# Neighbour gathers with an index bound, and gather buffers zeroed ahead by the SyncE queue

### Which function is being tuned?

```python
# x: (8, 1024, 128) f32, adj: (8, 1024, 1024) int32, S = 25
h = jnp.maximum(_layernorm(x), 0.0)
mask = adj != 0
scores = jnp.where(mask, -jnp.arange(N), -inf)
vals, idx = jax.lax.top_k(scores, S)          # the 25 lowest-numbered neighbours
valid = vals > -inf
feats = where(valid[..., None], h[idx], -inf)
agg = feats.max(axis=2)
agg = where((mask.sum(-1) <= S)[..., None], jnp.maximum(agg, 0.0), agg)
x = x + relu(concatenate([h, agg], -1) @ W + b)
# then x = x + L1(norm(x), adj); x = x + L2(norm(x), adj); x = x + L3(norm(x), adj)
```

### What does the change do?

A missing neighbour now gets the index 1,024, the gather is given an upper bound of 1,023 on the index and told that a higher one is no error, and the row of such an index isn't moved. So a buffer has to hold zeros beforehand: SyncE's queue copies a block of 128 x 3200 zeros from HBM into the buffer after each reduction, and GpSimd waits for that copy (`cleared`) and no longer for `reduced`. The first zeros of the three buffers come from ScalarE. The 128 zero rows of `h0_rows` are gone. The plain DMA that ends a sparse tile now writes one column block of 512 bytes a row, and counts for all that are left.

```diff
-        h0_rows = [nc.dram_tensor(f"h0_rows{q}", [N + P, C], F32, kind="Internal").ap() for q in range(2)]
-        blank = nc.dram_tensor("blank", [P, 2 * PAIRS * C], F32, kind="Internal").ap()
+        h0_rows = [nc.dram_tensor(f"h0_rows{q}", [N, C], F32, kind="Internal").ap() for q in range(2)]
+        blank = nc.dram_tensor("blank", [P, SAMPLES * C], F32, kind="Internal").ap()
...
+            def clear_slot(g, t):
+
+                sp.wait_ge(reduced, 8 * g + (-1, 0, -2, 1, 2, 3, 4, 5)[t])
+                sp.sem_inc(sp_turn, 1)
+                sp.dma_start(gath[:, t % GSLOTS, :], blank[:, :]).then_inc(cleared[t % GSLOTS], 16)
+
             load_x0(0, 0)
             load_adj(0, 0, first=True)
             load_adj(0, 1, first=True)
+            sp.wait_ge(cleared[0], 16)
+            sp.dma_start(blank[:, :], gath[:, 0, :]).then_inc(blank_stored, 16)
             store_h0(0, 0)
-            sp.wait_ge(consts_ready, 3)
-            for q in range(2):
-                sp.dma_start(h0_rows[q][N:N + P, :], gath[:, GSLOTS - 1, 0:C]).then_inc(zero_stored, 16)
-            sp.dma_start(blank[:, :], gath[:, GSLOTS - 1, 0:2 * PAIRS * C]).then_inc(zero_stored, 16)
+            sp.wait_ge(blank_stored, 16)
             load_adj(0, 2)
...
                 if ahead >= 1:
-                    for t in range(5, T):
-                        load_adj(g + 1, t)
+                    load_adj(g + 1, 5)
+                    load_adj(g + 1, 6)
+                    clear_slot(g + 1, 3)
+                    load_adj(g + 1, 7)
+                    clear_slot(g + 1, 4)
+                    clear_slot(g + 1, 5)
                 if ahead >= 2:
                     load_adj(g + 2, 0)
-                    sp.wait_ge(reduced, 8 * g + 8)
-                    sp.sem_inc(sp_turn, 1)
+                if ahead >= 1:
+                    clear_slot(g + 1, 6)
+                if ahead >= 2:
                     store_h0(g + 2, q)
                     load_adj(g + 2, 1)
+                if ahead >= 1:
+                    clear_slot(g + 1, 7)
+                if ahead >= 2:
                     load_adj(g + 2, 2)
+                    clear_slot(g + 2, 2)
+                    clear_slot(g + 2, 0)
                     load_adj(g + 2, 3)
                     load_adj(g + 2, 4)
+                    clear_slot(g + 2, 1)
...
-            nc.gpsimd.memset(gath[:, GSLOTS - 1, 0:2 * PAIRS * C], 0.0)
             nc.gpsimd.tensor_copy(ident_bf[:, :], ident[:, :]).then_inc(consts_ready, 1)
-            pool.wait_ge(zero_stored, 48)
...
                     in_offset=bass.IndirectOffsetOnAxis(ap=idx[:, t, s:s + 1], axis=0),
+                    bounds_check=N - 1, oob_is_err=False,
                 ).then_inc(gathered[t % GSLOTS], 16)
...
-                    if not (first and t < GSLOTS):
-
-                        pool.wait_ge(reduced, 8 * g + (-1, 0, -2, 1, 2, 3, 4, 5)[t])
+                    pool.wait_ge(cleared[t % GSLOTS], 16 * ((3, 3, 2)[t % GSLOTS] * g + t // GSLOTS + 1))
...
-                            nc.gpsimd.dma_start(gath[:, t % GSLOTS, (ALWAYS + 2 * k) * C:SAMPLES * C],
-                                                blank[:, 0:2 * (PAIRS - k) * C]).then_inc(done, 32 * (PAIRS - k))
+                            nc.gpsimd.dma_start(gath[:, t % GSLOTS, (ALWAYS + 2 * k) * C:(ALWAYS + 2 * k + 1) * C],
+                                                blank[:, 0:C]).then_inc(done, 32 * (PAIRS - k))
...
+            for slot in range(GSLOTS):
+                nc.scalar.memzero(gath[:, slot, :]).then_inc(cleared[slot], 16)
             copy_kinds(0, 0, 0)
...
-                    V.scalar_tensor_tensor(out=idx[:, t, :], in0=top[:, t, :], scalar=none_key[:, 0:1], in1=key_top[:, :],
-                                           op0=ALU.max, op1=ALU.subtract, reverse1=True).then_inc(idx_ready, 1)
+                    V.tensor_scalar(idx[:, t, :], top[:, t, :], -1.0, float(N), ALU.mult, ALU.add).then_inc(idx_ready, 1)
```

More of the change, by code:

```diff
@@ L59, in gnn_stack @@
         ones_bf = sb("ones_bf", [P, P], BF16)
-        none_key = sb("none_key", [P, 1], F32)
-        key_top = sb("key_top", [P, 8 * ROUNDS], F32)
         countdown = sb("countdown", [P, N], F16)
@@ L137, in gnn_stack @@
         score_w_sb = sem("score_w_sb")
-        zero_stored = sem("zero_stored")
+        blank_stored = sem("blank_stored")
+        cleared = [sem(f"cleared{i}") for i in range(GSLOTS)]
         sp_turn = sem("sp_turn")
@@ L260, in _ @@
             load_x(0, 0)
-            for t in range(3, T):
+            for t in range(3, 6):
                 load_adj(0, t)
+            clear_slot(0, 3)
+            load_adj(0, 6)
+            clear_slot(0, 4)
+            load_adj(0, 7)
+            clear_slot(0, 5)
             load_x0(1, 1)
             load_adj(1, 0)
+            clear_slot(0, 6)
+            clear_slot(0, 7)
             store_h0(1, 1)
@@ L267, in _ @@
             load_adj(1, 2)
+            clear_slot(1, 2)
             load_adj(1, 3)
+            clear_slot(1, 0)
             load_adj(1, 4)
+            clear_slot(1, 1)
             load_x(1, 1)
@@ L305, in _ @@
         def _(pool):
-            nc.gpsimd.iota(none_key[:, :], pattern=[[0, 1]], base=P, channel_multiplier=-1,
-                           allow_small_or_imprecise_dtypes=True)
-            nc.gpsimd.memset(key_top[:, :], float(N + P))
             nc.gpsimd.memset(ones_h[:, :], 1.0)
@@ L311, in _ @@
             nc.gpsimd.memset(ones_bf[:, :], 1.0)
-            nc.gpsimd.iota(countdown[:, :], pattern=[[-1, N]], base=N + P, channel_multiplier=0,
+            nc.gpsimd.iota(countdown[:, :], pattern=[[-1, N]], base=N, channel_multiplier=0,
                            allow_small_or_imprecise_dtypes=True)
@@ L326, in gather_slot, with gather @@
                     in_offset=bass.IndirectOffsetOnAxis(ap=idx[:, t, s:s + 1], axis=0),
+                    bounds_check=N - 1, oob_is_err=False,
                 ).then_inc(gathered[t % GSLOTS], 16)
-            def gather(g, q, first=False):
+            def gather(g, q):
                 pool.wait_ge(h0_stored, 16 * g + 16)
@@ L351, in gather @@
                         with pool.If(pairs == k):
-                            nc.gpsimd.dma_start(gath[:, t % GSLOTS, (ALWAYS + 2 * k) * C:SAMPLES * C],
-                                                blank[:, 0:2 * (PAIRS - k) * C]).then_inc(done, 32 * (PAIRS - k))
-            gather(0, 0, first=True)
+                            nc.gpsimd.dma_start(gath[:, t % GSLOTS, (ALWAYS + 2 * k) * C:(ALWAYS + 2 * k + 1) * C],
+                                                blank[:, 0:C]).then_inc(done, 32 * (PAIRS - k))
+            gather(0, 0)
             with pool.Fori(0, (B - 2) // 2) as pair:
```

### What does the profiler show before the change?

One profiled execution on the slowest core, in us unless ns is written; L12 is line 12 of the kernel. 1 busy time (PEld: TensorE's weight loads), 2 busy tenths in 40 slices (PEclk: granted clock), 3 DMA queues, 4 the chain that ended last, 5 costly groups with the idle time before them and its releaser, 6 DMA issues.

```text
span 2111.6 us, 18271 instructions
## 1 busy us (share of the span) xinstructions
PE 988.2 (47%) x5254; PEld 647.9 (31%) x5254; DVE 1620.8 (77%) x2542; ACT 690.2 (33%) x1133; POOL 1499.3 (71%) x1438
## 2 busy tenths in 40 slices
PE   0000253537427463455545653475535564265666
PEld 0000131524216241433225331353314332252353
DVE  8546786868979687879959788898969788774653
ACT  2001132333325142343333433342433333242453
POOL 5777777877777777777777777777777777785000
PEclk9999966766768767687767778586777778587888
DMA  4223322133211331133211331123211332112000
GB/s 147 82 62 104 108 69 60 50 93 120 67 60 57 118 99 56 57 92 122 70 60 51 105 122 56 58 89 119 80 59 48 98 111 64 49 53 68 0 1 10
DMA packets 93007, 158.09 MB, mean 75 GB/s; under 512 B 25364, under 2 KB 59416, under 8 KB 92888
## 3 DMA queue, kind: packets, MB, share of 16 engines
q0 software_dynamic: 47936, 104.95, 16.9%
q1 hardware_dynamic: 44952, 51.79, 7.5%
HBM read 147.33 MB, written 9.31 MB: 74 GB/s over the span
## 4 chain that ended last, share of the span: by engine, by line
POOL 57%; issue 23%; DVE 10%; PE 5%; ACT 2%; DMA 1%; POOLq 1%; DVEq 0%; ACTq 0%
POOL gath L324 56%; DVE top L606 2%; DVE agg L631 2%; DVE key L608 2%; PE psA L894 1%; DMA gath<-blank 1%; PE psB L972 1%; PE psA L936 1%; DVE score L652 1%; POOL gath L353 0%; DVE key L594 0%; DVE hcT L702 0%; PE psB L863 0%; DVE stats L568 0%; POOLq L345 0%
## 5 line engine op out<-in xcount | busy, mean ns | idle before, releaser
L324 POOL DMA_INDIRECT gath<-h_rows,idx x1392 | 1476.8, 1061 | 440.2 <-issue 422.3
L631 DVE TENSOR_REDUCE agg<-gath 128x128 f32<-128x3200 f32 x64 | 356.1, 5565 | 305.2 <-DMA gath<-h_rows,idx 172.8
L606 DVE MAX8 top<-key 128x8 f16<-128x1024 f16 x256 | 307.8, 1219 | 6.1 <-DVE key L594 2.0
L385 ACT ACTIVATE prob<-score,negmax 128x1024 f32<-128x1024 f32 x128 | 147.0, 1148 | 338.1 <-DVE negmax L652 212.7
L608 DVE MATCH_REPLACE8 key<-top,key 128x1024 f16<-128x1024 f16 x192 | 231.1, 1206 | 0.0
L972 PE MATMUL psB<-prob,gz 128*128 128x512 f32 x256 | 142.4, 689 | 155.1 <-ACT gz L395 155.1
L863 PE MATMUL psB<-ident,hn 128*128 128x128 f32 x192 | 52.2, 427 | 317.4 <-ACT hn L424 300.2
L894 PE MATMUL psA<-mask,score 128*128 128x512 bf16 x768 | 170.0, 381 | 1.6 <-ACT score L456 1.6
L424 ACT ACTIVATE hn<-xs,shift,root 128x128 f32<-128x128 f32 x168 | 66.9, 480 | 282.9 <-DVE shift L581 282.9
L863 PEld LDWEIGHTS psB<-ident,hn 128*128 128x128 f32 x192 | 33.8, 214 | 330.5 <-ACT hn L424 304.6
L936 PE MATMUL psA<-gn,probT 128*128 128x128 f32 x1024 | 133.4, 288 | 0.0
(11 more groups left out here) (127 smaller groups left out, 1773.1 us busy)
## 6 DMA issues: line engine op xcount, KB each, us to landing
raw<-in_adj_dram SPq DMA_DIRECT2D x64, 512.0 KB, 4.7
gath<-h_rows,idx POOLq DMA_INDIRECT x1392
h<-in_x_dram SPq DMA_DIRECT2D x8, 512.0 KB, 5.1
h_rows<-h SPq DMA_DIRECT2D x8, 512.0 KB, 3.8
xs<-in_x_dram SPq DMA_DIRECT2D x8, 512.0 KB, 3.8
gath<-blank POOLq DMA_DIRECT2D x8, 512.0 KB
out_dram<-xs SPq DMA_DIRECT2D x8, 512.0 KB
gath<-blank POOLq DMA_DIRECT2D x6, 640.0 KB
```

Of the source, the lines that this page charges most:

```text
L324: nc.gpsimd.indirect_dma_start(out=gath[:, t % GSLOTS, s * C:(s + 1) * C], out_offset=None, in_=h0_rows[q][:, :], in_offset=bass.IndirectO ...
L385: nc.scalar.activation(prob[:, t % 2, :], score[:, t % 2, :], ACT.Exp, bias=negmax[:, t:t + 1], scale=-1.0, accum_out=total[:, t:t + 1]).t ...
L606: last_pass[t] = step(V.max(top[:, t, eight], keys))
L631: V.tensor_reduce(out=agg[:, t, :], in_=gath[:, slot, :].rearrange("p (s c) -> p c s", c=C), axis=AX_X, op=ALU.max).then_inc(reduced, 1)
```

### How fast was the old version?

| what | before |
|---|---|
| measured time, median of 3 | 2122.84 us |
| the profiled execution's own time | 2113.4 us |
| its span in the profile | 2111.6 us |
| GpSimd busy | 1499.3 us (71%) |
| VectorE busy | 1620.8 us (77%) |
| ScalarE busy | 690.2 us (33%) |
| TensorE matmuls busy | 988.2 us (47%) |
| queue of GpSimd's DMAs | 47936 packets, 104.95 MB, 16.9% of 16 engines' span |
| queue of the other engines' DMAs | 44952 packets, 51.79 MB, 7.5% |
| the chain that ended last | GpSimd 57%, issue 23%, VectorE 10%, TensorE 5% |

### What was expected?

The prediction took GpSimd's generation of the 1,392 gathers to bound the kernel. Its sum of changes started at zero and added 3 us for clears, giving a forecast of 2,126 us, between 2,065 and 2,200 us.

### Did it help?

Slower: a run takes 3.5% more time than it did.

The changed kernel takes 2194.41 us, median of 4 runs (2188.74 to 2200.13), beside 2121.66 us for the kernel before (4 runs, 2115.54 to 2124.28). The ratio is 1.0347 with a 95% interval of 1.0311 to 1.0384: slower by about 73 us. The profiled execution took 2188.74 us, with a span of 2186.9 us.

The account below looks back on a forecast made before the run.

Parts of the forecast that it names:

- GpSimd's issuing sets the time: Row group of 1,392 indirect gathers: busy 1,476.8 us plus 422.3 us of issue gaps, 1,899 of the 2,111.6 us span.
- rows not moved save only DMA time: Gathers of missing neighbours: skipping rows saves DMA time, which GpSimd did not wait for, so nothing is gained.
- fits into the slack of that hand-over: Tile 6 to next graph's tile 0: 9 us clear fits 11.8 us slack, 14.7 us costs 20 us in all; 3 taken.
- a memset that GpSimd no longer has and three that ScalarE gets cancel out: Kernel start: GpSimd loses a 1.4 us memset, ScalarE gets three of 128x3200 before the first rows; net taken as zero.
- A skipped row might be cheaper for GpSimd: Sparse tiles' gathers: they would shorten, time below 2,080 us until VectorE sets the pace; faster by over 0.5% had chance 0.31.
- The sum begins at zero: Whole kernel: all 1,392 gathers stay at unchanged cost, start memsets cancel and saved DMA is worthless, so change starts at zero.
- the strongest way to the slower side: Every gather: comparing indices with the bound costs GpSimd 0.05 us, giving 2,193 us; slower by over 0.5% had chance 0.38.

### Why the prediction came out as it did

The kernel is bound by GpSimd's issuing of 1,392 indirect gathers, and the change makes each of them longer. The upper bound on the index, given to each gather, makes it longer: this is the main cause. The gathers before and after (durations are min/median/max in ns, then the first and last start in us):

```profile
L324 POOL DMA_INDIRECT gath<-h_rows,idx x1392: 940/944/3644, 21.0 to 1938.9; - x199
...
L344 POOL DMA_INDIRECT gath<-h_rows,idx x1392: 996/1000/3577, 20.6 to 2014.8; - x199
```

The median went from 944 to 1,000 ns, and 1,392 x 0.056 us = 78 us; measured were 73 us (2121.66 to 2194.41). The last gather starts in the kernel before at 1,938.9 us of 2,111.6, in the kernel after at 2,014.8 of 2,186.9. What follows it lasts about 172 us in both, so each added us of issuing is a us of time.

Giving the old kernel a bound that no index ever exceeds, with no clears and nothing skipped, gave 2197.43 us, the whole loss. Taking the bound away from the changed kernel and leaving the clears, so that missing neighbours fetch rows of zeros again, gave 2119.83 us, no loss at all. Over the runs the rise of a gather's median gives the rise of the time to within some 5 us:

| kernel | median of a gather, ns | 1,392 x its rise, us | measured rise, us |
|---|---|---|---|
| clears without the bound | 944 | 0 | -0.3 |
| change with the bound in a register | 997 | 74 | 70 |
| bound alone | 997 | 74 | 77 |
| the change | 1,000 | 78 | 73 |
| bound alone, excess an error | 1,011 | 93 | 94 |

A gather's mean lies above its median (1,061 beside 944 ns before) because 193 of the 1,392 were more than 60 ns longer than the median, up to 3.6 us. Beyond the median these took 162 us before and 161 us in the changed kernel (179 us with the bound alone), so this part is not where the change's loss lies. What makes them long was not tested.

Point by point:

- *GpSimd's issuing sets the time, and rows not moved save only DMA time, for which GpSimd didn't wait.* Right. The skipped rows and the shorter fill took GpSimd's queue from 104.95 to 59.20 MB, and the time is no better than with the bound alone and every row moved (2194.41 beside 2197.43 us, intervals of the ratios 1.0311 to 1.0384 and 1.0312 to 1.0384). The Trainium skill, on the page "DMA: Bandwidth & Descriptors", section "SWDGE vs HWDGE vs iDMA", says that a DMA of GpSimd has its descriptors computed in software by that engine, before any byte moves. The traces agree: 44% fewer bytes took nothing off the 1.00 us that a gather holds GpSimd.
- *A clear, the copy of zeros into a buffer between its reduction and its next gather, fits into the slack of that hand-over, with perhaps 3 us lost.* Right in mechanism, and the term is smaller. A clear was put at about 9 us, at most 14.7, against 11.8 us of slack. It took a median of 7.1 us, its longest 11.0, and GpSimd waited 0.9 us for clears in all; with the bound taken away, and so with gathers at the old pace, it took 7.4 us and GpSimd waited 0.6 us. The 9 and the 14.7 us were too high since they scaled a 768 KB store (4.2 us) and a 512 KB load (4.7 us) by bytes alone. A clear has 3.1 times the bytes of that load and took 1.5 times as long, so part of the time doesn't grow with the bytes. The same page of the Trainium skill, section "Anatomy of one DMA — SWDGE (gpsimd) path", fits a DMA with 2.0 us and 436,000 bytes for each further us; the estimate by it for the 1,638,400 bytes of a clear is 5.8 us. It is given for GpSimd's own DMAs, while this is SyncE's, and the measured 7.1 us decides.
- *At the start, a memset that GpSimd no longer has and three that ScalarE gets cancel out.* Right: the first gather starts at 20.6 us in the place of 21.0.
- *A skipped row might be cheaper for GpSimd, and the time then below 2,080 us.* This was the way to the faster side, and it didn't come: with a bound a gather's median is 997 ns where no row is skipped and 1,000 ns in the changed kernel, where none of the 1,392 took less than 996.
- *The sum begins at zero, since the gathers stay as many and cost the same.* This step failed, and with it the likeliest time of 2,126 us. The number of gathers stayed, their price did not: 56 ns more each. The price of the bound stood only as the strongest way to the slower side, at 0.05 us a gather and 2,193 us (2,192 by its own terms), and that side is what happened. That the 0.05 us lay so near the measured 0.056 was luck, as no row stood behind it, and the range of 2,065 to 2,200 us held the time only because it reached that far. No row of the kernel before priced a gather with a bound, and the sum then took the missing price for zero.

### What carries over to other kernels?

When the count of one engine's instruction, times its duration and the gap before it, is nine tenths of the span, first ask what a change does to that one duration, even by 5%, and price an option added to the instruction on a kernel that does nothing else. Bytes saved were worth nothing here, where the engine that issues the transfers sets the pace: real zero rows, fetched like all others, are cheaper than a bound that skips them. A large background copy on another queue can be free. Compare its landing time with the slack between the release of a buffer and its next use.

### What did the runs show of the hardware?

- A bound on the index lengthens an indirect gather of 128 rows on GpSimd by 53 ns (944 to 997) with skipping allowed, and by 67 ns (to 1,011) where an index above it is an error. The milder setting is the cheaper one.
- The added time depends on the skipped rows by 3 ns at most. The medians are 997 ns where none is skipped and 1,000 ns where the missing neighbours are (997 with the bound in a register).
- 1,392 register moves, one ahead of each gather, can't be told from nothing: 2194.41 us with them and 2190.35 without, and the median of a gather is 997 ns in a kernel with them and in one without.
- 61 copies of 1,600 KB from HBM by SyncE's queue, beside a steady row of gathers, land in a median of 7.4 us (6.0 to 12.0) and leave the gathers' median at 944 ns.
